# Splitting twelve of 24 weight tiles in the main loop's first group instead of in the front

## The edit

Tiles 0 to 3 and 16 to 23 are still split in the front, one in each front group and four after them. The other twelve (4 to 7, and 8 to 15, which the slots 4 to 7 and 16 to 23 of the first main group take) are loaded raw in that group, into the second x buffer (slots 4 to 7) or the buffer `hat` (slots 16 to 23), split straight into the ring buffer that TensorE reads, and stored in DRAM for the later uses. ScalarE writes the high half five slots ahead; the low half is GpSimd's for slots 4 to 7 and VectorE's, four slots ahead, for slots 16 to 23. Work, arithmetic and tiles are the same; each of the twelve is loaded once less.

```diff
         staged += [flat_tiles(t) for t in (z, hat, xgs[1])] * 2
-        SHARE = [2, 2, 3, 3, 3, 3, 2, 2]
+        IN_FRONT = [0, 1, 2, 3] + list(range(2 * HP, CUTS))
+        SHARE = [1] * G
         cuts_of = [range(sum(SHARE[:g]), sum(SHARE[:g + 1])) for g in range(G)]
-        LATE = range(sum(SHARE), CUTS)
+        LATE = range(sum(SHARE), len(IN_FRONT))
 
...
                 dst = raw_tile[i % RT].rearrange("p (w k n) -> p w k n", w=2, k=DK)
-                for w, cols in enumerate(raw_sources(i)):
+                for w, cols in enumerate(raw_sources(IN_FRONT[i])):
                     sp.dma_start(dst[:, w], cols).then_inc(rawt_loaded[i % RT], 16)
...
                 sp.wait_ge(tile_cut, i + 1)
-                sp.dma_start(cut_tiles[i], as_f32(cut_flat[i % CR])).then_inc(tile_stored[i % CR], 16)
-                if i + RT < CUTS:
+                sp.dma_start(cut_tiles[IN_FRONT[i]], as_f32(cut_flat[i % CR])).then_inc(tile_stored[i % CR], 16)
+                if i + RT < len(IN_FRONT):
                     load_raw(i + RT)
...
 
+        def lo_of(pool, lo, rough, hi, done):
+            n = lo.shape[1]
+            for o in range(0, n, 256):
+                last = pool.tensor_tensor(lo[:, o:o + 256], rough[:, o:o + 256], as_f32(hi[:, o:o + 256]), ALU.subtract)
+            last.then_inc(done, 1)
+
         def front_pool(pool):
...
 
-            def lo_of(lo, rough, hi, done):
-                n = lo.shape[1]
-                for o in range(0, n, 256):
-                    last = pool.tensor_tensor(lo[:, o:o + 256], rough[:, o:o + 256], as_f32(hi[:, o:o + 256]), ALU.subtract)
-                last.then_inc(done, 1)
-
             power(0)
...
                     hi, lo = cut_parts(i)
-                    lo_of(lo, raw_tile[i % RT], hi, tile_cut)
+                    lo_of(pool, lo, raw_tile[i % RT], hi, tile_cut)
                 if 2 <= g < EARLY + 2:
...
                     pool.wait_ge(raw_hi, j + 1)
-                    lo_of(pieces[j][2], staged[j], pieces[j][1], raw_lo)
+                    lo_of(pool, pieces[j][2], staged[j], pieces[j][1], raw_lo)
 
...
                     for r in range(NR, CR):
-                        act.wait_ge(tile_stored[r], 16 * (CUTS // CR))
+                        act.wait_ge(tile_stored[r], 16 * (len(IN_FRONT) // CR))
                 act.activation(pieces[j][1], staged[j], ACT.Copy).then_inc(raw_hi, 1)
...
         PER = SL + UNITS
+        FRESH = [4, 5, 6, 7] + list(range(2 * HP, 3 * HP))
+
+        def fresh_at(n):
+            return len(IN_FRONT) + FRESH.index(n)
+
+        def loads_until(n):
+            return sum(m not in FRESH for m in range(n % NR, n + 1, NR))
+
+        def fresh_raw(n):
+            half = 1 - n % 2
+            return flat_tiles(xgs[1] if n < HP else hat)[:, half * 2 * DK * P:(half + 1) * 2 * DK * P]
+
+        def fresh_parts(n):
+            return tile_flat[n % NR][:, 0:2 * DK * P], tile_flat[n % NR][:, 2 * DK * P:4 * DK * P]
+
         PASSES = ((0, 0), (0, 1), (1, 0))
...
                             sp.wait_ge(unit_done, UNITS * h + m - SL + 1)
-                    i = (r // (2 * HP)) * HP + r % HP if r < SL else 2 * HP + (r - SL) % NF
-                    sp.dma_start(as_f32(tile_flat[n % NR]), cut_tiles[i]).then_inc(tile_loaded[n % NR], 16)
+                    i = tile_of(r)
+                    if n - NR in FRESH:
+                        p = fresh_at(n - NR)
+                        sp.wait_ge(tile_stored[p % CR], 16 * (p // CR + 1))
+                    if n in FRESH:
+                        dst = fresh_raw(n).rearrange("p (w k n) -> p w k n", w=2, k=DK)
+                        if n == FRESH[0]:
+                            sp.wait_ge(raw_lo, len(pieces))
+                        elif n == 2 * HP:
+                            sp.wait_ge(z_started, 1)
+                        elif n == 2 * HP + 1:
+                            sp.wait_ge(lane_turned, 3)
+                        for w, cols in enumerate(raw_sources(i)):
+                            sp.dma_start(dst[:, w], cols).then_inc(rawt_loaded[fresh_at(n) % RT], 16)
+                    else:
+                        sp.dma_start(as_f32(tile_flat[n % NR]), cut_tiles[i]).then_inc(tile_loaded[n % NR], 16)
+
+                def tile_of(r):
+                    return (r // (2 * HP)) * HP + r % HP if r < SL else 2 * HP + (r - SL) % NF
+
+                def store_fresh(n):
+                    p = fresh_at(n)
+                    sp.wait_ge(tile_cut, p + 1)
+                    sp.dma_start(cut_tiles[tile_of(n)], as_f32(tile_flat[n % NR])).then_inc(tile_stored[p % CR], 16)
 
...
                 for r in range(CR):
-                    sp.wait_ge(tile_stored[r], 16 * (CUTS // CR))
+                    sp.wait_ge(tile_stored[r], 16 * (len(IN_FRONT) // CR))
                 for g in range(G):
...
                         load_tile(PER * g + r)
+                        if g == 0 and r - 1 in FRESH:
+                            store_fresh(r - 1)
                 store_x3(G - 1)
...
 
+                def fresh_lo(n):
+                    p, (hi, lo) = fresh_at(n), fresh_parts(n)
+                    pool.wait_ge(tile_cut, p)
+                    pool.wait_ge(cut_hi, p + 1)
+                    lo_of(pool, lo, fresh_raw(n), hi, tile_cut)
+
                 def slots(g):
                     x2_apply(g)
+                    if g == 0:
+                        fresh_lo(FRESH[0])
                     if g:
...
                     add_bias(z[:, :, :], hat[:, :, :], BO1).then_inc(z_started, 1)
+                    if g == 0:
+                        for n in FRESH[1:HP // 2]:
+                            fresh_lo(n)
                     for q in range(2):
...
                     act.activation(o_p[0], bank[5][:, S:2 * S], ACT.Copy).then_inc(o_hi_ready, 1)
+
+                def fresh_hi(n):
+                    p, (hi, lo) = fresh_at(n), fresh_parts(n)
+                    act.wait_ge(rawt_loaded[p % RT], 32 * (p // RT + 1))
+                    act.activation(hi, fresh_raw(n), ACT.Copy).then_inc(cut_hi, 1)
 
...
                     o_hi(g, s)
+                    if g == 0 and s + 5 in FRESH and s + 5 > FRESH[0]:
+                        fresh_hi(s + 5)
                     if s == SL - 2:
...
                     save_qk(g, 2)
+                    if g == 0:
+                        fresh_hi(FRESH[0])
 
...
                 def tile_in(n):
-                    pe.wait_ge(tile_loaded[n % NR], 16 * (n // NR + 1))
+                    if n in FRESH:
+                        pe.wait_ge(tile_cut, fresh_at(n) + 1)
+                    else:
+                        pe.wait_ge(tile_loaded[n % NR], 16 * loads_until(n))
                     return tile_p[n % NR]
...
 
-                def attention_normed(q):
+                def attention_normed(g, q):
+                    if g == 0 and q in (1, 2):
+                        dve.wait_ge(tile_cut, fresh_at(FRESH[-2] if q == 1 else FRESH[-1]) + 1)
                     apply_to(lane_tiles(lane_of(q)), of(z), of(hat), lane_normed)
...
                     elif j == 2:
-                        attention_normed(q)
+                        attention_normed(g, q)
                     elif j == 3:
...
                     o_lo(N)
+                    if g == 0 and s + 4 in FRESH[HP // 2:]:
+                        p, (hi, lo) = fresh_at(s + 4), fresh_parts(s + 4)
+                        dve.wait_ge(tile_cut, p)
+                        dve.wait_ge(cut_hi, p + 1)
+                        dve.tensor_tensor(lo, fresh_raw(s + 4), as_f32(hi), ALU.subtract).then_inc(tile_cut, 1)
                     if q:
...
                     step(8)
-                    attention_normed(3)
+                    attention_normed(g, 3)
                     gated_lo(g, 4)
```

## The computation

```python
def reference(...):
    x = x + _L0_xcond_ref(cond, _layernorm(x), ctx, W, U)   # softmax over the batch of v^T tanh(k W + q U)
    x = x + _L0_ffn_ref(_layernorm(x), ...)                 # 256 -> 64, 16 relus each, -> 256
    x = x + _L1_xcond_ref(_layernorm(x), cond, ctx, ...)    # below
    x = x + _L1_ffn_ref(x, router_w, wg, wu, wd)            # eight experts, top 2, capacity 640
    return x

def _L1_xcond_ref(x, t, context, ...):                      # 16 heads of 64; x is 16 x 256 x 256
    h1 = adaln(x, t, norm1_w, norm1_b)
    x = mha(h1, h1, attn1_wq, attn1_wk, attn1_wv, attn1_wo, attn1_bo) + x
    h2 = adaln(x, t, norm2_w, norm2_b)
    x = mha(h2, context, attn2_wq, attn2_wk, attn2_wv, attn2_wo, attn2_bo) + x
    h3 = adaln(x, t, norm3_w, norm3_b)
    u = h3 @ ff_w1 + ff_b1
    a, gate = split(u, 2)
    return a * gelu(gate) @ ff_w2 + ff_b2 + x
```

## The kernel as it stood

| | |
|---|---|
| median of three executions | 2520.0 us |
| the profiled execution | 2521.47 us, span 2519.7 us |
| mean granted TensorE clock | 0.965 of full |
| TensorE (PE) matmuls busy | 2364.1 us, 94% |
| VectorE (DVE) busy | 1782.8 us, 71% |
| ScalarE (ACT) busy | 1501.8 us, 60% |
| GpSimd (POOL) busy | 512.7 us, 20% |
| stores of split tiles | 24 of 512 KB, median 6.4 us to landing |
| loads of split tiles | 384 of 512 KB, median 3.5 us to landing |

### Profiler output for the unedited kernel

How to read it: one execution, slowest core, us unless ns; L and a number is a source line. 1 busy time by engine, 2 the same in 40 slices (tenths; PEclk the granted TensorE clock), 3 DMA queues, 4 the chain that set the end, 5 groups by cost and what they waited for, 6 DMA issues and landing times. The chain is left out here.

```text
span 2519.7 us, 50783 instructions
## 1 busy us (share of the span) xinstructions
PE 2364.1 (94%) x19574; PEld 2110.6 (84%) x19574; DVE 1782.8 (71%) x4776; ACT 1501.8 (60%) x4487; POOL 512.7 (20%) x475
## 2 busy tenths in 40 slices
PE   8879999999999999999999999999999932999997
PEld 6668888889888988898898889888988831899997
DVE  5578787677777777777787777777777667454552
ACT  3466676676667666766666676667666510444442
POOL 5420111012001200110121012001200101556653
PEclk9879999999999999999999999999999965999999
DMA  8833244235322632343244225322522411234331
GB/s 279 288 100 108 85 137 153 81 93 161 125 85 85 183 111 85 110 142 125 78 150 143 85 85 169 125 83 86 176 94 92 135 67 48 88 97 118 93 78 22
DMA packets 128956, 292.78 MB, mean 116 GB/s; under 512 B 15351, under 2 KB 69835, under 8 KB 128715
## 3 DMA queue, kind: packets, MB, share of 16 engines
q1 hardware_dynamic: 121036, 278.89, 35.1%
q0 software_dynamic: 7680, 10.65, 2.4%
HBM read 263.13 MB, written 26.38 MB: 115 GB/s over the span
## 5 line engine op out<-in xcount | busy, mean ns | idle before, releaser
L1078 ACT ACTIVATE arena<-bank,nmx 128x256 f32<-128x256 f32 x1024 | 481.1, 486 | 30.4 <-DVE nmx L1531 27.3
L1084 ACT ACTIVATE arena<-bank 128x512 f32<-128x512 f32 x464 | 254.9, 597 | 282.5 <-PE bank L1311 280.8
L1281 PE MATMUL bank<-parts 128*128 128x256 f32 x3072 | 410.8, 284 | 2.5 <-DVE parts L1526 2.5
L1281 PEld LDWEIGHTS bank<-parts 128*128 128x128 f32 x3072 | 386.3, 192 | 3.9 <-DVE parts L1526 2.9
L1531 DVE TENSOR_REDUCE nmx<-bank 128x2 f32<-128x512 f32 x512 | 330.0, 679 | 28.6 <-PE bank L1302 26.9
L1540 DVE TENSOR_SCALAR arena<-arena,rrec 128x256 f32<-128x256 f32 x1024 | 324.6, 359 | 17.9
L937 POOL TENSOR_SCALAR veps<-aggr 128x2 f32<-128x2 f32 (+1 forms) x56 | 13.4, 240 | 1342.6 <-DVE aggr L1497 1120.3
L1319 PE MATMUL bank<-arena 128*64 128x256 f32 x2048 | 277.5, 392 | 8.5 <-ACT arena L1089 4.7
L1311 PE MATMUL bank<-ident,arena 128*128 128x128 f32 x2048 | 279.3, 279 | 1.6 <-DVE arena L1540 1.6
L1302 PEld LDWEIGHTS bank<-parts 64*128 64x128 f32 x3072 | 197.1, 185 | 92.0 <-issue 85.2
L1536 DVE RECIPROCAL rrec<-rsum 128x2 f32<-128x2 f32 x512 | 84.6, 165 | 249.5 <-ACT arena L1078 248.6
(11 more groups left out here) (295 smaller groups left out, 3630.7 us busy)
## 6 DMA issues: line engine op xcount, KB each, us to landing
parts<-cut_tiles SPq DMA_DIRECT2D x384, 512.0 KB, 3.5
cut_tiles<-parts SPq DMA_DIRECT2D x24, 512.0 KB, 6.4
attn<-in_L_ffn_wd_dram SPq DMA_DIRECT2D x8, 1024.0 KB, 5.7
attn<-in_L_ffn_wg_dram SPq DMA_DIRECT2D x7, 1024.0 KB, 5.1
attn<-in_L_ffn_wu_dram SPq DMA_DIRECT2D x7, 1024.0 KB, 8.5
xg<-in_x_dram SPq DMA_DIRECT2D x12, 512.0 KB, 6.4
ctx_nat<-in_ctx_dram SPq DMA_DIRECT2D x12, 512.0 KB, 4.8
out_dram<-z SPq DMA_DIRECT2D x8, 512.0 KB, 5.2
```

Source lines behind the costliest of these rows:

```text
L1078: last = act.activation(probs[N % 2][u][:, t, :], bank[u][:, t * S:(t + 1) * S], ACT.Exp, bias=nmx[:, u, t:t + 1], accum_out=rsum[:, u, t: ...
L1084: act.activation(pT[u][:, :, :], bank[2 + u][:, :].rearrange("p (k q) -> p k q", k=BT), ACT.Copy).then_inc(pT_saved, 1)
L1281: last = pe.matmul(b[:, w * S:(w + 1) * S], tile[i][:, w, k, :], src[j][:, k, cols], start=(k == 0 and n == 0), stop=(k == DK - 1 and n == 2))
```

## Expected

In the front it took TensorE as the engine to watch, losing time where the DMA engines were full. 2520.0 - 10.1 (front) + 3.5 (first main group) gave about 2513.5 us, between 2507.5 and 2523.

## Timing with the edit

New time over old: 0.9965, so close to no change.

The kernel after takes 2512.56 us (median of 8 executions, 2510.86 to 2513.51), against 2521.09 us for the kernel before on the same chip (8 executions, 2519.13 to 2522.68). The ratio is 0.9965, with a 95% interval of 0.9955 to 0.9975: faster by 8.5 us. The profiled execution took 2513.51 us, with a span of 2511.8 us; the span before was 2519.7 us.

The account below looks back on a forecast made before the run.

Parts of the forecast that it names:

- the main mechanism: Front: TensorE loses 6.4 and 3.7 us where DMA engines are full; with fewer tiles nearly all 10.1 us returns.
- two terms: Nearly 10.1 us gained back in the front, and 3.5 us paid in the first main group.
- the late load: Front, before the bias transpose: TensorE loses 3.7 us waiting for the Win load while the DMA engines are full.
- all of the lost time as waiting: Front: 6.4 us lost between groups and 3.7 us before the bias transpose, both where the DMA engines are full.
- cost of 3.5 us: First main group: added high and low halves delay ScalarE and VectorE; 3.5 us, an estimate from the slack.
- some four slots: First main group: halves do not fit where VectorE also scales layer 0's attention or adds a lane; part of 3.5 us.
- raw tiles that land late: First main group: SyncE first waits for an earlier tile, so in-order ScalarE delays the next exponentials; part of 3.5 us.
- a slowdown of 18 us: Main loop: all twelve raw loads land late, about 1.5 us a slot, 18 us in all, 2528 us; chance of slower 0.14.
- the tail of the front: From the sums to the first projection: a chain of VectorE and TensorE steps that only moves earlier.

## Afterwards

### Why the prediction was right, and where its steps were not

The prediction was 2513.5 us; 2512.56 us was measured, and the direction, the range and the main mechanism held. Its two terms came out close to size (10.1 us against 10.2 us returned in the front, 3.5 us against 3.4 us paid in the main loop), the second for another reason than it gave. That the total came within 1 us is in part luck: it forecast a gain of 6.6 us from a time before of 2520.0 us, and the gain was 8.5 us from 2521.1 us.

**Main cause: the front was held up by its own weight traffic, with GpSimd's low halves as a second limit close behind.** It was predicted that full DMA engines cost TensorE 6.4 us between the front's groups and 3.7 us at a late load, and that thinning the traffic returns nearly all of this 10.1 us. In the profiles the change returned 6.5 us between the groups and 3.7 us in the last group and the wait behind it. That bytes are the first cause was shown by two runs. With the raw loads and stores of the twelve tiles cut to 8 of 128 partitions and all other work kept, the kernel before took 2514.34 us instead of 2522.25 us on that chip. With GpSimd's low halves of ten tiles cut and the bytes kept, it took 2521.01 us against 2521.93 us, no change. The chain from bytes to TensorE goes through ScalarE, as the traces show it: it waited 14.2 us in the front for raw tiles, in program order ahead of the tanh that TensorE's next product needs; with the change it waits 0.0 us. The Trainium skill ("DMA: Bandwidth & Descriptors", "Where 436 GB/s comes from") says that for transfers between HBM and SBUF the HBM side binds, near 358 GB/s. The 355 GB/s of the full stretch from 60 to 80 us lies there, but the stretch from 40 to 60 us moved 365 GB/s and the one from 60 to 64 us 385 GB/s, so the measurements do not bear 358 GB/s out as a ceiling here.

**A step that was incomplete: one limit was named where two lay close together.** With the bytes gone and the rest kept, 2.9 of 6.5 us stayed lost, with GpSimd busy for 29.50 of 32 us. Only with GpSimd's low halves of ten tiles cut as well were all groups 8.64 us apart (2511.69 us). The change took both away at once, as it took the bytes and the low halves out of the front, so the forecast came out right without having seen the second limit. (The group starts that it read, 40.91 and 49.55 us, open groups 3 and 4 counted from 0, not 2 and 3; its lengths are right.)

**A step that was read in the wrong stretch: the late load.** The wait of 3.7 us for the last small load (Win, behind the front's last group) was put into the stretch in which the DMA engines are full, 60 to 80 us. It fell at 90 to 93.8 us; from 90 to 94 us their share was 0.82, at 254 GB/s. The load was late at its issue: SyncE, which issues in order, came to it at 90.91 us, 0.9 us after TensorE had run out of work. Two things move that issue. With most bytes of the twelve tiles gone and every transfer kept, SyncE came to it at 84.84 us and TensorE waited 0.21 us. With 36 tiny loads added to the kernel after, hardly any bytes, a wait of 2.42 us came back, 1.2 us net, and the groups stayed as they were.

**A cost that was left out: the lower clock behind a wait.** The prediction counted all of the lost time as waiting. In the kernel before, TensorE idled 2.79 us at 65 us, and the next 16 matmuls took 5.38 us instead of 3.69 us at a mean granted clock of 0.68: 1.7 us of the 6.4 us. After the wait of 3.73 us the granted clock was 0.50 until about 99 us, and the 64 matmuls of the sums over layer 0's attention took 15.0 us until the product behind them started, against 14.2 us at 1.00 in the kernel after.

**A step that was wrong: why the main loop pays.** A cost of 3.5 us was predicted and 3.4 us came, 0.7 us in slot 1 and 2.6 us in slots 13, 18, 19 and 21 (a slot is one attention step of the main loop; each is counted from the weighing of the slot before to its own). The prediction gave two sources: some four slots in which VectorE has other work as well, and raw tiles that land late, with ScalarE waiting for them, which was also its way to a slowdown of 18 us. The second hardly came: ScalarE waited for one raw tile in the main loop, for 0.8 us. The 2.6 us come from VectorE: its low half of 0.68 us stands ahead of work that TensorE waits for, as in slot 19, where a transpose waits 1.03 us for the normalised rows. With these low halves cut to 8 columns, and every load, store and ScalarE copy kept, the four slots fell from 26.7 to 24.2 us (24.1 before). VectorE was not full there (16.22 of 20 us from 260 to 280 us): what costs is where the operation stands in its order. That the size came out right with one of two sources missing is luck.

**Terms that were missing.** The prediction held that the tail of the front, up to the main loop's first projection, only moves earlier. Four more differences separate the two profiles: 1.0 us gained from the sums to the first projection, of which 0.8 us is the lower clock just named; 2.6 us gained from there to slot 0; 2.0 us lost at the very start, in work that the change does not touch (below); and 0.5 us lost at the end of the program.

Of the 2.6 us, 1.6 us was a wait of TensorE. In the kernel before:

```profile
158.37 2.39 POOL L948 TENSOR_TENSOR z<-hat,bias_bc 128x1024 f32<-128x1024 f32 x1
158.19 2.72 DVE L1540 TENSOR_SCALAR arena<-arena,rrec 128x256 f32<-128x256 f32 x2
160.96 1.09 PE L1311 MATMUL bank<-ident,arena 128*128 128x128 f32 x8 [1.55 <-DVE arena L1540]
```

GpSimd's addition of a bias ran just when VectorE was to scale probabilities, and two operations that take 0.62 us elsewhere took 2.72 us. In the kernel after, GpSimd makes the first new low half before that addition; the same pair took 0.84 us, and TensorE did not wait for it. The addition then ran from 151.39 us for 2.37 us and held up a pair of slot 1 (2.01 us), which is in the 0.7 us lost there. The traces of all seven kernels agree: where the main loop is that of the kernel before, the addition overlaps the earlier pair, which takes 2.61 to 2.72 us; where it is that of the kernel after, it overlaps the later one, with 1.69 to 2.01 us. The Trainium skill ("SBUF — State Buffer", "Who interferes with whom") says that GpSimd and some VectorE operations take a shared port pair exclusively, each for a whole instruction; the 2.72 us agree, but no run here changed that alone, so this cause is argued from the traces.

The remaining 1.0 us of this stretch is a value projection of 12 matmuls that took 1.76 instead of 2.76 us, as the granted clock rose earlier: it was 0.50 from 151 to 153 us before, and 0.86 from 142 to 143 us after. This is not to be put down to the change. With the kernel after and only its VectorE low halves shortened, which come later, the same 12 matmuls took 2.76 us again. So one of the unforeseen gains (1.0 us) and one of the losses (2.0 us) belong to the single profiled execution. Together the four differences are 1.1 us; with 10.2 us from the front and 3.4 us paid in the main loop they make up the 7.9 us between the two profiled executions.

### What to carry to other kernels

When a stretch has a full resource, work out for the same stretch how busy the next one would be without it: here removing bytes alone would have uncovered GpSimd at 29.50 of 32 us, and only taking both gave the whole gain. Work moved into a stage with idle time on its engine still costs what it delays in program order, so look for the operation behind it that the bottleneck waits for. A load that is late may be late at its issue: compare the time of its issue with the time its user ran out of work (here 90.91 and 90.02 us), and look at the transfers that stand ahead of it on the same queue. A wait of TensorE can cost more than its own length: here one of 2.79 us was followed by matmuls that took 1.7 us longer.

### What was not expected of the hardware

The first 16 matmuls of the first product took 6.17 us in the profiled execution of the kernel after and 5.56 to 5.92 us in three of the experiments, but 3.72 us in the kernel before and in the other two, with the same instructions of TensorE ahead of them and a granted clock given as 1.00. The Trainium skill ("TensorE: Matmul & The Clock Gate", "Part 1: The HAM clock gate") says that TensorE starts at the lower clock and that the number of slow matmuls at a kernel's start varies from run to run; the times fit that, the clock column does not show it, and no run here settles it. It moves one execution by about 2 us, a quarter of this change's effect, so two single executions are not to be compared for differences of this size. The issue of a transfer on SyncE also depends on more than the transfer. Three tile stores with the six raw loads behind them took SyncE 6.1 us in the kernel before (81.08 to 87.21 us) and 4.1 us (77.73 to 81.85 us) with most bytes of the twelve tiles taken away. Only the three stores were smaller in that run; the six raw loads had their full size, and yet each pair of them was issued in 0.88 or 0.89 us instead of 1.26 to 1.63 us.
